# The key's token shift as two accumulated products in an RWKV-7 layer with a routed MLP

## What was changed

The key's mix `xn + dx * x_k` on VectorE is dropped. Its matrix is prepared once in two parts, `W_k * x_k` (`past_k`) and `W_k - W_k * x_k`; TensorE then accumulates two products in PSUM, one of the current tokens and one of the tokens one step earlier, which stand 16 columns further left in the same tile. The buffer of the old mix stays, as GpSimd's `rkb`. All three tables of places are new; the regular one has 9 `keep` for 11, the first chunks' 35 for 20, the last chunks' 24 for 18.

```diff
 AT = {
-    "sq0": -31, "x_in": -31, "j0": -29, "rs0": -29, ... "mix_k": -15, "k": -15, "mix_g": -13, "th_d": -13,
-    "rep": (-18, 4, 7, 11), "keep": (-7, 1, 1, 1, 14, 28, 62, 93, 94, 95, 95), "gate": 2, ...
+    "sq0": -32, "x_in": -29, "j0": -30, "rs0": -30, ... "k": -15, "mix_g": -15, "th_d": -14,
+    "rep": (-16, 6, 6, 8), "keep": (-31, -30, -28, -3, -1, 30, 64, 89, 92), "gate": -3, ...
 }
 AT_FIRST = {
-    "keep": (-24, -23, -16, -8, -2, -1, 2, 6, 15, 15, 23, 26, 33, 36, 39, 51, 60, 62, 95, 95), ...
+    "keep": (-31, -30, -30, -29, -28, -15, -12, -11, -10, -8, -7, -7, -5, 1, 5, 5, 7, 7, 9, 19, 21, 26, 29, 30, 31, 33, 39, 44, 52, 53, 54, 60, 64, 81, 93), ...
 }
 AT_LAST = {
-    "keep": (-18, -10, -7, -2, 1, 13, 19, 27, 28, 31, 32, 59, 59, 60, 86, 89, 91, 93), ...
+    "keep": (-32, -17, -3, -2, -2, 1, 4, 7, 20, 21, 29, 31, 31, 31, 35, 55, 55, 62, 62, 64, 65, 84, 86, 92), ...
 }
-TILES, MADE = 13, 28
+TILES, MADE = 13, 30
...
+            def shifted(c, bank_, name, q, made):
+                pe.wait_ge(s["made"], MADE)
+                pe.wait_ge(s["xn"], c.count())
+                mm(bank_, w(name), xn[c.slot][:, B:B + COLS], start=True, stop=False)
+                mm(bank_, past_of[q][:], xn[c.slot][:, 0:COLS], start=False, stop=True).then_inc(s[made], 1)
...
                 if at == c.place["k"]:
-                    pe.wait_ge(s["mix_k"], c.count())
                     pe.wait_ge(s["ln1"], c.count())
-                    one(pre_b[:], w("W_k"), mix["k"][:], "k")
+                    shifted(c, pre_b[:], "W_k", "k", "k")
...
                         act.wait_ge(s["xn"], (c + -1).count())
-                        for q in "kvrg":
+                        for q in "vrg":
                             act.wait_ge(s["mix_" + q], (c + -1).count())
+                        for n in ("k",):
+                            act.wait_ge(s[n], (c + -1).count())
...
+                for q, name in (("k", "W_k"),):
+                    const(ts(past_of[q][:], w(name), v("x_" + q), None, ALU.mult))
+                    const(tt(w(name), w(name), past_of[q][:], ALU.subtract))
...
-                for q, read in (("k", "rkb_ps"), ("v", "a_t"), ("r", "r"), ("g", "b_t")):
+                for q, read in (("v", "a_t"), ("r", "r"), ("g", "b_t"),):
                     if at == c.place["mix_" + q]:
...
                 if at == c.place["rkb"]:
                     pool.wait_ge(s["rec"], c.count())
-                    pool.wait_ge(s["k"], c.count())
+                    if c.has(1):
+                        pool.wait_ge(s["rkb_ps"], (c + -1).count())
                     pool.wait_ge(s["k2"], c.count())
                     tt(rkb[:], rec[:], k2[:], ALU.mult).then_inc(s["rkb"], 1)
```

More of the change, by code:

```diff
@@ L27 @@
 AT = {
[3 rows of a table removed]
[L31 to L35, removed]
[3 rows of a table removed]
@@ L39 @@
[L39 to L43, removed]
[5 rows of a table added]
+    "val_sb": -8, "k_t": -7, "r_t": -7, "rec": -5, "a_t": -5, "rkb": -5, "g1": -4, "rkb_ps": -3, "kki": -3,
@@ new lines @@
+    "th_g": -3, "gate": -3, "b_t": -2, "g2": -2, "bonus": 0, "bonus_b": 1, "x_res": 21, "gsq": 34, "grs": 35,
[3 rows of a table added]
+    "ej": 59, "esq": 60, "ers": 60, "d_ers": 61, "h": 63, "router": 63, "pick_sb": 64, "best": 64,
+    "onehot": 64, "masks": 64, "h_e": (65, 65, 67, 68), "pick": 65,
+    "moe": (66, 66, 67, 68, 69, 69, 69, 70, 70, 70, 70, 70, 71, 71, 71, 72, 74, 74, 75, 76, 76, 76, 77, 77, 77, 78, 79, 79, 80, 80, 81, 81),
+    "act": (68, 70, 77, 80), "y1b": 69, "mo": (78, 78, 79, 80, 81, 82, 84, 86), "d_lrs": 85, "lsq": 87,
@@ L44 @@
+    "y2": 87, "lj": 87, "lrs": 91, "lxh": 92, "res": 92, "store": 95,
 }
 AT_FIRST = {
[4 rows of a table removed]
[L50 to L53, removed]
[3 rows of a table removed]
@@ L57 @@
[L57 to L61, removed]
+    "c0": -31, "sq0": -31, "x_in": -31,
+    "keep": (-31, -30, -30, -29, -28, -15, -12, -11, -10, -8, -7, -7, -5, 1, 5, 5, 7, 7, 9, 19, 21, 26, 29, 30, 31, 33, 39, 44, 52, 53, 54, 60, 64, 81, 93),
[3 rows of a table added]
@@ new lines @@
+    "val_c": -16, "kks": -16, "v": -15, "val": -13, "cum": -13, "val_sb": -13, "k2": -12,
+    "rep": (-12, 1, 4, 10), "r": -11, "kk": -11, "r_t": -11, "a_t": -11, "p": -10, "g1": -10, "rkb": -9,
+    "rec": -9, "kki": -9, "rkb_ps": -8, "b_t": -8, "th_g": -8, "k_t": -7, "gate": -5, "bonus": -4, "g2": -3,
+    "bonus_b": 1, "x_res": 29, "gsq": 34, "grs": 34, "gj": 36, "gxh": 38, "fsq": 39, "gaff": 39, "gg": 39,
+    "wo": 40, "x2": 41, "fc": 41, "frs": 43, "d_frs": 43, "fj": 45, "x2x": 47, "xf": 48, "fxh": 49, "kf": 51,
@@ new lines @@
+    "hid": (52, 54, 56, 57), "f1": (52, 52, 53, 53, 54, 54, 55, 55), "f2": (56, 57, 57, 57, 57, 57, 57, 58),
+    "d_ers": 58, "y1": 58, "ec": 58, "ej": 59, "esq": 59, "ers": 59, "h": 63, "router": 63, "pick_sb": 64,
+    "best": 64, "onehot": 64, "masks": 64, "h_e": (65, 65, 67, 68), "pick": 65,
+    "moe": (66, 66, 67, 68, 69, 69, 70, 70, 70, 71, 71, 71, 71, 71, 72, 73, 75, 75, 75, 76, 76, 77, 77, 77, 78, 78, 78, 79, 79, 79, 81, 81),
+    "y1b": 67, "act": (67, 71, 78, 79), "mo": (79, 79, 81, 81, 82, 83, 85, 86), "d_lrs": 84, "lsq": 86,
@@ L62 @@
+    "y2": 87, "lj": 87, "lrs": 89, "lxh": 92, "res": 92, "store": 93,
 }
 AT_LAST = {
[L64 to L71, removed]
[3 rows of a table removed]
-    "best": 63, "onehot": 63, "y1b": 64, "esq": 64, "masks": 64, "ers": 65, "pick_sb": 66,
@@ L76 @@
[L76 to L79, removed]
+    "c0": -32, "x_in": -32,
+    "keep": (-32, -17, -3, -2, -2, 1, 4, 7, 20, 21, 29, 31, 31, 31, 35, 55, 55, 62, 62, 64, 65, 84, 86, 92),
[3 rows of a table added]
+    "mix_g": -13, "kks": -13, "v": -12, "p": -11, "cum": -11, "rep": (-11, -6, 0, 11), "k2": -10, "val": -9,
@@ new lines @@
+    "r": -8, "kk": -8, "val_sb": -7, "k_t": -7, "r_t": -7, "rec": -6, "a_t": -5, "rkb": -5, "g1": -5,
+    "kki": -3, "g2": -3, "th_g": -3, "rkb_ps": -1, "b_t": 0, "bonus": 0, "gate": 2, "bonus_b": 12, "gsq": 33,
+    "grs": 35, "x_res": 35, "gj": 36, "d_frs": 36, "gxh": 39, "fsq": 39, "gaff": 39, "gg": 39, "frs": 39,
+    "wo": 40, "x2": 41, "fc": 41, "fj": 42, "x2x": 45, "fxh": 48, "xf": 49, "hid": (51, 54, 57, 64), "kf": 53,
+    "f1": (53, 53, 53, 54, 54, 55, 56, 57), "d_ers": 55, "f2": (56, 56, 57, 57, 57, 58, 58, 59), "ec": 59,
@@ L80 @@
+    "y1": 60, "ej": 60, "y1b": 61, "h": 64, "best": 64, "onehot": 64, "esq": 64, "ers": 64, "router": 66,
+    "masks": 66, "pick_sb": 66, "h_e": (67, 68, 69, 70), "pick": 67,
+    "moe": (68, 68, 68, 69, 70, 70, 70, 71, 71, 72, 72, 73, 73, 73, 74, 75, 75, 75, 76, 77, 78, 78, 78, 78, 79, 79, 79, 80, 80, 81, 83, 83),
+    "act": (68, 73, 74, 81), "mo": (79, 79, 82, 82, 83, 84, 84, 84), "lsq": 81, "d_lrs": 86, "lj": 87,
+    "store": 87, "y2": 88, "lxh": 94, "res": 94, "lrs": 95,
 }
@@ L168, in build @@
         wa_past = sb("wa_past", C)
+        past_of = {q: sb("past_" + q, C) for q in "k"}
         ident_bf = sb("ident_bf", C, BF16)
@@ L237, in build @@
         names = """x_in x_res stored consts_in w_in b1_in tiles made
-            wo_turned wo_sb wo_c wv_turned wv_sb wv_c bo_c c0 sq0 j0 ln0 rs0 row_rs0 xh0 x1 c1 sq1 j1 ln1 rs1 row_rs1 xh1 xn carry dx mix_k mix_v mix_r mix_g
+            wo_turned wo_sb wo_c wv_turned wv_sb wv_c bo_c c0 sq0 j0 ln0 rs0 row_rs0 xh0 x1 c1 sq1 j1 ln1 rs1 row_rs1 xh1 xn carry dx mix_v mix_r mix_g
             wa th_w low_a k key v val_c val_rep0 val_rep1 val_mm val r rec g1 th_g w2 th_d dec a2 th_a cum p inv_p
```

## What the kernel has to compute

```python
x = _ln(x, ln_pre_w, ln_pre_b)
xn = _ln(x, ln_attn_w, ln_attn_b)
dx = _shift(xn) - xn          # previous token minus this one
xr = xn + dx * x_r
xk = xn + dx * x_k            # likewise xw, xv, xa, xg
r = xr @ W_r
k = xk @ W_k
v = xv @ W_v
...
def step(state, inp):         # 512 steps, one per token
    r_t, d_t, k_t, v_t, a_t, b_t = inp
    sa = jnp.einsum('bhij,bhj->bhi', state, a_t)
    state = state * d_t[:, :, None, :] + sa[..., None] * b_t[:, :, None, :] + v_t[..., None] * k_t[:, :, None, :]
    return (state, jnp.einsum('bhij,bhj->bhi', state, r_t))
...
x = x + o * g @ W_o           # then a squared-relu MLP, then the routed MLP
```

## Where the time went without the edit

| | us |
|---|---|
| median of 3 runs | 1196.5 |
| the profiled execution | 1195.53 |
| its span | 1193.7 |
| TensorE busy (matmul) | 1054.8 (88%) |
| VectorE busy | 940.2 (79%) |
| ScalarE busy | 605.3 (51%) |
| GpSimd busy | 650.4 (54%) |
| mean granted TensorE clock | 0.968 |

### Profiler output for the unedited kernel

One profiled execution on the slowest core, in us unless ns is written; L12 is line 12 of the kernel. 1 busy time (PEld: TensorE's weight loads), 2 busy tenths in 40 slices (PEclk: granted clock), 3 DMA queues, 4 the chain that ended last, 5 costly groups with the idle time before them and its releaser, 6 DMA issues.

```text
span 1193.7 us, 19599 instructions
## 1 busy us (share of the span) xinstructions
PE 1054.8 (88%) x6099; PEld 713.3 (60%) x6099; DVE 940.2 (79%) x2283; ACT 605.3 (51%) x965; POOL 650.4 (54%) x885
## 2 busy tenths in 40 slices
PE   4676689999998999999998989999999999988976
PEld 2243356666565757666665757566666656666755
DVE  4468778898989888898988888898889888876320
ACT  2424364736465574637464564647364654733341
POOL 0246665665656656566656666665556566555200
PEclk9769899999999999999999999999999999999989
DMA  3324123342424233432424232333425233221110
GB/s 126 67 40 75 33 45 71 63 89 42 100 47 86 56 61 69 78 72 52 94 42 96 56 74 56 67 71 62 90 41 102 45 84 57 52 58 36 37 27 18
DMA packets 136496, 75.58 MB, mean 63 GB/s; under 512 B 15292, under 2 KB 129980, under 8 KB 136264
## 3 DMA queue, kind: packets, MB, share of 16 engines
q1 hardware_dynamic: 136392, 74.33, 31.0%
HBM read 11.35 MB, written 4.19 MB: 13 GB/s over the span
## 4 chain that ended last, share of the span: by engine, by line
PE 36%; DVE 20%; SPq 19%; issue 10%; ACT 8%; DMA 6%; POOL 0%; DVEq 0%; ACTq 0%; POOLq 0%
SPq L314 10%; SPq L301 6%; PE fin_b L564 6%; PE fin_a L564 5%; DMA val_rep<-val_c 5%; PE sa_ps L405 5%; DVE state L898 4%; PE mid_ps L356 4%; PE pre_a L356 3%; DVE upd L894 3%; PE var_ps L586 3%; ACT L600 3%; SPq L298 3%; DVE kv L871 2%; DVE s_a L884 1%
## 5 line engine op out<-in xcount | busy, mean ns | idle before, releaser
L1071 POOL TENSOR_TENSOR plus_kv<-state,kv 128x128 f32<-128x128 f32 x512 | 283.3, 553 | 406.1 <-DVE state L898 383.1
L405 PE MATMUL sa_ps<-s_a,con 128*128 128x128 f32 x1024 | 226.0, 303 | 55.8 <-DVE s_a L884 53.2
L405 PEld LDWEIGHTS sa_ps<-s_a,con 128*128 128x128 f32 x1024 | 172.3, 193 | 168.7 <-DVE s_a L884 137.7
L1063 POOL TENSOR_TENSOR s_r<-state,r_t 128x256 f32<-128x256 f32 x256 | 244.7, 956 | 3.3 <-DVE state L898 3.3
L894 DVE TENSOR_TENSOR upd<-sa_ps,b_t 128x128 f32<-128x128 f32 x512 | 146.2, 286 | 84.6 <-PE sa_ps L405 80.7
L898 DVE TENSOR_TENSOR state<-upd,plus_kv 128x128 f32<-128x128 f32 x512 | 191.8, 375 | 17.6
L884 DVE TENSOR_TENSOR s_a<-state,a_t 128x128 f32<-128x128 f32 x512 | 149.4, 292 | 18.5
L564 PE MATMUL fin_b<-h_e,mat 128*128 128x256 f32 x512 | 136.9, 394 | 4.0 <-ACT pick L770 4.0
L871 DVE TENSOR_TENSOR kv<-val_rep,k_t 128x512 f32<-128x512 f32 x128 | 117.8, 921 | 23.9 <-DMA val_rep<-val_c 23.3
L600 ACT ACT_TABLE_LOAD x101 | 129.6, 1283 | 1.8
L564 PE MATMUL fin_a<-h_e,mat 128*128 128x256 f32 x512 | 127.9, 379 | 0.0
(11 more groups left out here) (198 smaller groups left out, 1725.9 us busy)
## 6 DMA issues: line engine op xcount, KB each, us to landing
val_rep<-val_c SPq DMA_DIRECT2D x512, 64.0 KB, 2.4
rs_p<-row_rs SPq DMA_DIRECT2D x128, 64.0 KB, 2.1
x_in<-xT SPq DMA_DIRECT2D x16, 256.0 KB, 3.0
rs_p<-row_rk SPq DMA_DIRECT2D x64, 64.0 KB, 2.4
x_res<-xT SPq DMA_DIRECT2D x16, 256.0 KB, 3.0
rs_m<-row_frs SPq DMA_DIRECT2D x64, 64.0 KB, 2.1
rs_f<-row_ers SPq DMA_DIRECT2D x64, 64.0 KB, 2.1
rs_f<-row_lrs SPq DMA_DIRECT2D x64, 64.0 KB, 2.1
```

What stands on the lines that cost most here:

```text
L405: mm(sa_ps[:, 0:STATE], k("sum8"), s_a[:], start=True, stop=True).then_inc(s["sa"], 1)
L1063: tt(part, states, r.unsqueeze(2).broadcast_to([128, 2, N, B]), ALU.mult).then_inc(s["s_r"], 1)
L1071: tt(plus_kv[:, (t % 2) * STATE:(t % 2 + 1) * STATE], st(t), kv[:, at:at + STATE], ALU.add).then_inc(s["plus_kv"], 1)
```

## On the chip

Slower: a run takes 1.2% more time than it did.

The changed kernel takes 1209.7 us (median of 4 runs, 1208.38 to 1212.28) against 1196.3: the ratio is 1.0116, with a 95% interval of 1.0088 to 1.0144. It is slower by 13 us, and the time lies outside the forecast range.

What follows compares the result with a forecast made beforehand. The prediction took TensorE as the limit in the full part (busy 112.3 us of 120), with filler work on both engines. It summed 1196.5 - 5.5 (regular chunks) - 2 (start) = 1189 us, range 1172 to 1206.

Steps and rivals of the forecast that it cites:

- 0.3 to 0.6 us a chunk for VectorE's lighter load: In each of 12 regular chunks, the mix's 0.94 us off VectorE was to gain 0.3 to 0.6 us, 4 to 7 us.
- TensorE's load stays level: Per regular chunk, TensorE gets one more product, 1.0 us, and loses two keeps, 1.1 us: about -0.1 us.
- The last chunks: Their table gets 24 keeps for 18; the forecast put the effect there at nothing.
- The start: First chunks, 60 to 180 us: 30 more keeps mostly fall where TensorE waits and may hold the clock up; 2 us gained, uncertain by 10.
- The named way to lose: Second product falls where TensorE holds up the scan, dropped keeps stood in idle time: 16 x 1.0 us more, 1213 at worst.

## Afterwards

### Why the prediction was wrong

The forecast was 1189 us, 7 faster; the kernel became 13 us slower.

**The main cause is TensorE's second product for the key, and nothing comes back for it.** With the change's new tables, the kernel took 1194.6 us with the mix on VectorE and one product, 1194.5 with no mix and one product, 1204.9 with the mix and two products, and 1209.7 with no mix and two products. So the second product costs 10 us with the mix kept and 15 without it. In a regular chunk (the sum of the median steps over chunks 5 to 12 of the 16, counted from 0) it costs 0.88 us, which would be 14 us over 16 chunks, and the mix taken off VectorE gains 0.00. Over the whole kernel with two products, the one without the mix was even 4.8 us slower; a part of that goes with a lower clock, and the rest stays open.

**The step that failed: 0.3 to 0.6 us a chunk for VectorE's lighter load.** The prediction said itself that work taken off an engine counts only where the other isn't full, and then credited a third to two thirds of the mix's 0.94 us. In the step where the mix stood, VectorE did hold up the scan, and the step got 0.67 us shorter (4.51 to 3.84, new tables and one product in both). But TensorE had used that very time to work off its queue. With the wait gone, the next sums over heads stood behind that queue, and the steps behind took the 0.67 us back: 65.46 us a chunk with and without the mix. VectorE's busy time fell by 9.0 us in the whole kernel, and its idle time ahead of `upd`, the operation that needs the sum, rose from 106.5 to 116.8.

**"TensorE's load stays level" held in the regular chunk, partly by luck, and was no gain.** The forecast set one more product (1.0 us) against two dropped idle ones (`keep`, products whose result nobody reads; 1.1 us). The new tables alone bring the regular chunk from 66.19 to 65.46 us, the second product brings it to 66.34. Both prices were too high: they were busy times of groups of records, and in those the end of a product counts although the next one has started. In the trace of the changed kernel the key's two products start 0.86 us apart (622.30 and 623.16), and the two passes of an idle product follow each other after 0.22 us, which makes 0.43 us for it. By distances the balance is 0.0 us instead of -0.1: the two errors nearly cancel. The Trainium skill (TensorE: Matmul & The Clock Gate, Step-by-step: what each phase is for) says that a matmul alone lasts longer than the spacing of a stream of them, as the drain of one lies under the next; the trace agrees, with two records of 592 ns in 0.86 us. That it was just the two dropped idle products that made the tables' 0.73 us was not tested; the tables move many other operations too.

**The last chunks, put at nothing without a reason, are the second step that failed.** The last chunks' table has six idle products more, and each chunk has the second product: by the distances above about 3.4 us of TensorE's time a chunk, an estimate. Chunks 13 and 14 take 142.7 us in the profiled execution after the change and 132.2 before; from chunk 15 on the two are level (143.4 and 143.2). About 3 us of these 10.5 belong to that execution, in which the clock fell to half in chunk 13 (71.4 us, against 68.4 at full clock with the mix computed too). With one product the new tables lose 6.1 us there with the mix (the clock was at half for 3.4 us of it) and 4.2 without. Which entry of the table does it stays open: with the old table for the last two chunks put back alone, the kernel took 1222.3 us, and with the old regular table alone 1230.3, most likely because a table does not fit a neighbour from the other set. So the tables won 10.1 us up to chunk 12 and lost 7.9 behind it, and the new tables alone came out level (ratio 0.9994, 0.9978 to 1.0011).

**The start came out near its figure.** The forecast had 2 us gained, uncertain by 10, by more idle products and a higher clock. Up to chunk 2 the tables alone gained 4.7 us, the full change 0.7; from 60 to 180 us the granted clock rose from 0.78 and 0.89 to 0.89 and 0.94. With so wide a margin the hit says little. Whether the clock was the cause of the 4.7 us was not isolated.

**The named way to lose was, in its first half, the one that happened.** It said that the second product falls where TensorE already holds up the scan and that the dropped idle products had stood in free time: 1213 us at worst, which lay outside the forecast's own range of 1172 to 1206. The product did cost nearly its full length, 0.88 us in a regular chunk. The second half was not tested by itself; the new tables as a whole, with two idle products fewer, shortened the regular chunk by 0.73 us.

The fold alone (no mix, two products) with the old tables cost only 6.4 us (1202.0 against 1195.6). There a regular chunk went from 66.19 to 66.22 by medians: the step of the mix fell by 0.59 us, the one behind it grew by 1.06, and step 26 (from 0) fell by 0.68. That last figure is not firm. Step 26 took 2.04 to 2.07 us in five of the eight chunks and 2.73 to 2.75 in the other three, and with the fold, the old regular table and the new tables for the first and last chunks its median stayed at 2.74 and the chunk took 66.70. So the same regular table with the same fold gives 66.2 or 66.7. That the old order has some slack there which the new one has squeezed out fits, but is only argued; why the fold costs 6 us in one set of tables and 15 in the other stays open.

### What to carry to other kernels

When two engines alternate on a chain and both carry filler work, an operation taken off one may be worth nothing, as here, until it is known what the other did in the meantime. Look at how far behind its input the other engine's chain product starts: in the step behind the mix it was 0.34 us with the new tables, the mix and one product, and 1.58 us in the changed kernel. Price matmuls by the distance of their starts and not by their durations, and judge an order of operations only as a whole, with its borders: one table of the set exchanged cost 13 and 21 us.

### What the runs showed of the hardware

The granted clock fell to half in the middle of the profiled execution of the changed kernel, where the kernel before had it full from 152 to 1155 us. The stretch ahead of it and two such stretches (length; busy us and instructions of TensorE, its weight loads, VectorE, ScalarE and GpSimd; clock; DMA share; GB/s):

```profile
977.60:984.40 6.80, 5.51 (x41) 2.95 (x40) 6.44 (x13) 2.33 (x4) 4.74 (x6) 1.00 0.55 99
984.40:991.20 6.80, 5.95 (x14) 4.16 (x14) 3.28 (x9) 0.83 (x2) 1.80 (x3) 0.52 0.63 160
994.60:998.00 3.40, 3.39 (x14) 2.05 (x15) 1.63 (x9) 0.00 (x0) 0.56 (x1) 0.54 0.01 2
```

TensorE was busy 5.51 of the 6.80 us before the clock fell, and no single wait of it was over 0.7 us. The stretches lie in chunk 13 and at its border to chunk 14; a third stood at 322 us. Chunk 4 took 68.1 us and chunk 13 71.4, against 66.6 and 68.4 with the mix computed too, whose records have full clock in both of these chunks: by that, about 4.5 us of this one execution, an estimate. It fits that its 1212.3 us are above the 1208.4 to 1210.5 of the other three, which had a mean clock of 0.980 (0.972 in the profiled one), and that of the two traces with two products the one without the mix is 5 us longer while their regular chunks are equal. For the medians, 1209.7 without the mix and 1204.9 with it, the mean clocks of 0.980 and 0.980 to 0.983 leave a part of those 5 us open. Of the clock's two levels, 1.2 and 2.4 GHz, the stretches above are the lower.

TensorE's busy share was 88% before and after, at 1.2% more time. The Trainium skill (Perfetto Trace Analysis, the note at its start) calls matmul busy time a bad metric for how close a kernel is to its roofline, because matmuls are pipelined. In this case the share did not tell the two kernels apart either. VectorE's wait for the sum did not do it alone: it grew from 80.7 to 128.9 us in all, but the new tables alone, which cost no time, account for 21.9 of these 48.2 us (102.6). The cost showed in the length of the same steps in kernels that differ in one operation.
